# Down bias of a transformer layer added to the stored x1 in the first up projection, and relus issued behind the next unit's first copy

### What does this kernel compute?

```python
x1 = _layernorm(x + attn(x))                       # 1024 rows x 2048 per core
w_up   = dequant4bit(w_up_q, w_up_scale).T         # H = 8192
y1 = x1 @ w_up + b_up + x1 @ w_up_lora_a @ w_up_lora_b
x2 = relu(y1)
w_down = dequant4bit(w_down_q, w_down_scale).T
y2 = x2 @ w_down + b_down + x2 @ w_down_lora_a @ w_down_lora_b
out = _layernorm(x1 + y2)
```

### What was edited?

The bias is added to each of the eight 1 MB row blocks of `zd` as soon as x1 is stored there and the first unit (or, for later blocks, a later unit) of group 0 is done, in one transfer each, with rows of 8 KB in place of 2 KB. The stores of all groups come behind them; the waits for earlier stores ahead of the bias are gone, and so is the wait in `store` on x1 being stored. The relus of units n-2 (rows 2n) and n-1 (second half of rows 2n+1) are now issued behind the copy of unit n's first product.

```diff
                 k = cp_slot(F, s, r)
-                if F < 2:
-                    e.wait_ge(d_z[i], 32)
                 e.wait_ge(sem, count)
                 e.dma_start(zd[i, :, q:q + 512], s_cp[k][:, :], accum_op=ALU.add).then_inc(d_ba[k], 16)
 
+            for i in range(NT):
+                e.wait_ge(d_z[i], 32)
+                e.wait_ge(pc_12, 24 + max(i - 1, 1))
+                e.dma_start(zd[i, :, :], bd[0:1, :].to_broadcast([128, D]), accum_op=ALU.add).then_inc(d_bd, 16)
+            e.wait_ge(d_bd, 16 * NT)
             for g in range(LAST):
-                if g > 0:
-                    for k in range(8):
-                        e.wait_ge(d_ba[k], 16 * 4 * g)
-                    for n in range(8):
-                        e.wait_ge(pc_12, 24 + 8 * g + max(n, 1))
-                        for q in range(2):
-                            q0 = 1024 * (g - 1) + 512 * q
-                            e.dma_start(zd[n, :, q0:q0 + 512], bd[0:1, q0:q0 + 512].to_broadcast([128, 512]),
-                                        accum_op=ALU.add).then_inc(d_bd, 16)
-                    e.wait_ge(d_bd, 16 * 16 * g)
                 for F in (2 * g, 2 * g + 1):
...
                         if n == 0:
                             relu_b(B)
-                        elif n < 7:
-                            if n > 1:
-                                relu_a(B + n - 1)
-                                relu_b(B + n)
                         elif n == 7:
                             relu_b(B + 7)
                             relu_a(B + 6)
-                        else:
+                        elif n == 8:
                             relu_a(B + 7)
                     elif s in (1, 6):
                         chain_read(B + n, s)
-                        if (n, s) == (2, 1):
-                            relu_a(B)
-                            relu_b(B + 1)
+                        if s == 1 and n >= 2:
+                            relu_a(B + n - 2)
+                            relu_b(B + n - 1)
```

### What does the profiler show before the change?

One profiled execution on the slowest core, in us unless ns is written; L12 is line 12 of the kernel. 1 busy time (PEld: TensorE's weight loads), 2 busy tenths in 40 slices (PEclk: granted clock), 3 DMA queues, 4 the chain that ended last, 5 costly groups with the idle time before them and its releaser, 6 DMA issues.

```text
span 1500.5 us, 20480 instructions; the slowest of 8 cores (1479.6 to 1500.5 us)
## 1 busy us (share of the span) xinstructions
PE 1459.6 (97%) x6864; PEld 650.3 (43%) x6864; DVE 959.6 (64%) x1135; ACT 327.7 (22%) x521; POOL 144.7 (10%) x196
## 2 busy tenths in 40 slices
PE   6999999999999999999999989999989999999997
PEld 2444444444444444444444433444434444443443
DVE  0687643444453357889888769487876683785844
ACT  4001111222222211133321222221223221331011
POOL 1100000000000000000013210131211142000000
PEclk9999999999999999999999999999999999999999
DMA  9985659424559366543249996579775598233522
GB/s 181 169 143 85 112 86 147 82 44 75 104 99 154 56 223 177 149 109 83 76 86 168 156 92 100 71 112 151 133 101 78 85 158 128 75 99 113 215 94 85
DMA packets 93716, 174.53 MB, mean 116 GB/s; under 512 B 40240, under 2 KB 48944, under 8 KB 85424
## 3 DMA queue, kind: packets, MB, share of 16 engines
q0 software_dynamic: 27648, 85.08, 40.6%
q1 hardware_dynamic: 65392, 87.11, 20.5%
q10 hardware_dynamic: 576, 1.05, 0.3%
HBM read 174.38 MB, written 50.33 MB: 150 GB/s over the span
## 4 chain that ended last, share of the span: by engine, by line
PE 84%; DMA 6%; DVE 6%; issue 2%; ACT 1%; DVEq 0%; SPq 0%; ACTq 0%; POOL 0%; POOLq 0%
PE pb L632 37%; PE pb L809 17%; PE pb L694 7%; PE pb L711 7%; PE pb L494 7%; PE pb L830 6%; DMA s_su<-ups 3%; DMA zd<-s_cp 2%; DVE s_wu L1263 2%; DVE s_wd L1338 1%; PE pb L477 1%; PE pb L649 1%; DMA s_wf<-wq 1%; PE pb L763 0%; DMA s_pt<-s_p 0%
## 5 line engine op out<-in xcount | busy, mean ns | idle before, releaser
L632 PE MATMUL pb<-s_x1t,s_wu 128*128 128x512 f16 x768 | 177.5, 379 | 0.0
L809 PE MATMUL pb<-s_po,s_x 128*128 128x512 bf16 x768 | 170.4, 379 | 0.1
L1263 DVE SCALAR_TENSOR_TENSOR s_wu<-s_q8u,s_su 128x2048 bf16<-128x2048 int8 x64 | 144.0, 2284 | 21.2 <-DMA s_su<-ups 21.2
L632 PE MATMUL pb<-s_tf,s_su 128*128 128x512 f16 x512 | 123.5, 387 | 12.6 <-DVE s_su L1091 6.7
L809 PE MATMUL pb<-s_po,s_x2s 128*128 128x512 bf16 x576 | 126.4, 379 | 2.4 <-DVE s_cp L1327 2.3
L830 PE MATMUL pb<-s_wd,s_x 128*128 128x512 bf16 x512 | 117.9, 383 | 4.1 <-DVE s_wd L1338 4.1
L809 PEld LDWEIGHTS pb<-s_po,s_x 128*128 128x128 bf16 x768 | 74.3, 98 | 91.5 <-issue 3.2
L330 POOL DMA_DIRECT2D zd<-s_cp x96 | 83.1, 1078 | 301.3 <-DVE s_cp L1327 287.4
L632 PEld LDWEIGHTS pb<-s_x1t,s_wu 128*128 128x128 bf16 x768 | 72.8, 98 | 90.6 <-issue 6.9
L711 PE MATMUL pb<-s_wo,s_ct 128*128 128x512 bf16 x512 | 111.2, 379 | 0.0
L1028 ACT ACTIVATE s_cp<-pb 128x512 f32<-128x512 f32 x96 | 56.4, 598 | 221.7 <-PE pb L809 153.5
(11 more groups left out here) (169 smaller groups left out, 1751.9 us busy)
## 6 DMA issues: line engine op xcount, KB each, us to landing
zd<-s_cp POOLq DMA_DIRECT2D x96, 256.0 KB, 10.0
s_q8u<-upq SPq DMA_DIRECT2D x64, 256.0 KB, 4.7
s_q8w<-dnq SPq DMA_DIRECT2D x20, 512.0 KB, 7.1
s_w<-wk POOLq DMA_DIRECT2D x8, 1024.0 KB, 18.4
s_w<-xk POOLq DMA_DIRECT2D x8, 1024.0 KB, 19.9
s_w<-wv POOLq DMA_DIRECT2D x8, 1024.0 KB, 9.6
s_z<-xr SPq DMA_DIRECT2D x8, 1024.0 KB, 16.6
s_wo<-wo POOLq DMA_DIRECT2D x8, 1024.0 KB, 17.1
```

The costliest lines, as they stand in the source:

```text
L632: mm = e.matmul(out, lhs(N, s, c), rhs(N, s, c), start=(c == 0 and s in (1, 5, 2)), stop=(c == 7), skip_group_check=(s not in (1, 5, 2)))
L809: mm = e.matmul(pb[bank][:, :], down_lhs(s, c, r), po_slot(F, kind)[:, c, :], start=(c == 0 and s in (1, 2, 5)), stop=(c == 7), skip_group ...
L1263: e.scalar_tensor_tensor(s_wu[U % 3][:, u % 2, :, :], s_q8u[:, k % 2, :, :], 7.5, s_su[:, k % 2:k % 2 + 1, :].to_broadcast([128, DC, 128]) ...
```

### How fast was the old version?

| what | value |
|---|---|
| time, median of 3 (lowest to highest) | 1504.43 us (1493.77 to 1504.43) |
| profiled execution: its time, span of its slowest core (core 3) | 1502.07 us, 1500.5 us |
| spans of cores 0 to 7 | 1480.3, 1488.2, 1490.8, 1500.5, 1479.6, 1490.8, 1479.8, 1490.2 us |
| mean granted TensorE clock, cores 0 and 3 | 0.998, 0.993 |
| busy share of the span: PE, DVE, ACT, POOL | 97%, 64%, 22%, 10% |
| chain that ended last: PE, DMA, DVE | 84%, 6%, 6% |
| of it on transfers of the up scales, `s_su<-ups` | 3% |
| DVE waiting for `s_su<-ups` from 860 to 960 us, core 3 | 12.8 us in 3 waits |

### What was expected?

The prediction took TensorE to bound the kernel, idle for only a few per cent. From 1504.4 us, about 14 us less on the slowest core and 3 us more for group 0 gave 1493 us, range 1482 to 1510 us.

### Faster or slower?

New time over old: 1.0213, so slower.

The changed kernel takes 1530.63 us (median; 1528.77 to 1531.05) against 1503.86 us before: a ratio of 1.0213, 95% interval 1.0162 to 1.0265. The ratios here are taken over executions in which no die showed a lowered clock and are not simply the quotient of the two medians, which is 1.0178 here. The kernel is slower, outside the range that was forecast. All eight cores now lie close together, from 1519.1 to 1527.2 us, where before they lay between 1479.6 and 1500.5 us.

What follows compares the result with a forecast made beforehand.

Steps and rivals of the forecast that it cites:

- The time is bound by TensorE: Whole kernel: TensorE idles only a few per cent, mostly where the bias is added, in groups 1 and 2's up projections.
- About 14 us come back on the slowest core: Core 3: about 11 us from groups 1 and 2, 1 or 2 from the clock, 2 from the earlier copy.
- The 11 us: Core 3's TensorE idle time in the up projections, 6.75 us in group 1 and 4.1 us in group 2, expected back.
- The base of the sum: The time before the change, 1504.4 us, from which 14 us were taken and to which 3 us were added.
- The earlier copy of the first product: Can return part of the 5.8 us that TensorE waited for this copy, say 2 us; relus come hardly later.
- Group 0 is charged 3 us: Group 0's up projection, slowest core: 8 MB of accumulation there costs 3 us, as VectorE has little slack.
- The share of 0.33: Busy share of the transfers in group 0's up projection, behind calling the engines otherwise two thirds free.
- The strongest way to the other side: Group 0: three 1 MB transfers hold each load 20 us; some 20 us of stall replace the 14, giving 1511 us.
- the stated range: The forecast range for the changed kernel's time, 1482 to 1510 us, around 1493 us.

### Why was the prediction wrong?

The main cause of the outcome: in group 0's up projection the bias transfers, three of 1 MB released at once and each accumulating, hold up the loads of the next weights, and VectorE, which is busiest there (104.81 of 120 us in the kernel before), passes the wait on to TensorE. With them in group 0 as changed the kernel takes 1.0213 of the time of before, with the relus moved and the bias left in groups 1 and 2 0.9974, and with the relus moved and no bias transfer at all 0.9949.

- **The time is bound by TensorE, and the little that can be won sits in the up projections of groups 1 and 2.** Right. With the bias gone from there, TensorE was busy for all of the 320 us from 860 to 1180 us on core 3, at full clock.
- **About 14 us come back on the slowest core.** The mechanism held, the size was off. Leaving the bias out altogether, with the relus moved, gained 0.5% (0.34 to 0.68%), some 8 us. The 11 us were read from the worst core of one execution; other cores had lost from 0 to 9 us in group 1 and hardly anything in group 2. The base of the sum, 1504.4 us, was a high one too: the kernel before had medians of 1498.5 and 1496.0 us in the two later sets of runs.
- **The earlier copy of the first product returns some 2 us.** Borne out in direction: with the relus alone moved the kernel takes 1492.8 us, a ratio of 0.9974 (0.9954 to 0.9993), 1 to 7 us less. But the sum counted part of it twice, as the waits for this copy lie for the most part within the 11 us: on core 3 of the kernel before, 3.1 of the 4.1 us in group 2 and about 1.5 of the 6.75 us in group 1 were waits for the copy, and not for VectorE's weight sums.
- **Group 0 is charged 3 us, since rows of 8 KB are four times longer and the DMA engines are otherwise two thirds free.** This step failed. TensorE idled for 33.8 us of 140 us in group 0 on core 0, and with the slower clock behind the stalls the core was some 45 us behind (an estimate from the number of products), against the kernel with only the relus moved. The share of 0.33 is the mean of a stretch and says nothing of how long one load has to wait. A MB of accumulation took 9.3 us of all 16 DMA engines, so the three that were released together are 28 us of work, and the loads moved about one row for each row of 1.22 us of the bias (197 packets to 193 in the last 13 us of VectorE's first long wait). The up scales took 22.4 us to land (median, 665 to 725 us, core 0) where they took 2.5 us in the same stretch with the relus alone moved. And the longer rows were no help: with rows of 2 KB in the same place the time was 1524.7 us, 1.0184.
- **The strongest way to the other side, 20 us holds of each load and 1511 us.** This way said that the three transfers together hold each weight load for 20 us and that VectorE passes most of it on. It is what happened, with its mechanism, and larger: VectorE of core 0 waited 20.8 and 18.8 us for up scales and passed 15.3 us of each to TensorE, on every core it waited 39 to 40 us in all, and the lower clock behind the stalls, which this way left out, came on top with about 11 us. It counted some 20 us of stall; there were two stalls of 15.3 us. The prediction gave it no chance of its own: 1511 us is 0.4% above the time of before and just outside the stated range, and the 0.15 stood for a loss of over 1%, which is what came.

What the harm is made of, by runs that changed one thing each. The burst: with one 1 MB transfer for each finished unit instead of three at once, and so the later ones later, the kernel takes 1508.0 us, 1.0075 (1.0051 to 1.0099). The accumulation: the same bytes written plainly to another buffer give 1511.4 us, 1.0104 (1.0061 to 1.0146), about half of the loss. Which of the two is the larger the intervals don't say; the parts overlap and don't add up. The place is a part by itself: the transfers of before, 4 MB in pieces of 256 KB, give 1.0095 when they run in groups 0 and 1, and 0.9974 in groups 1 and 2, both with the relus moved. In these, the second of the two groups lost next to nothing in either place; no run shows why. That group 0 loads the raw down weights in its up projection and that VectorE is fullest there are two readings of this; no run here parts them.

### What carries over to other kernels?

Before background traffic is moved to another stage, look at the loads that it meets there and at the slack of whoever waits for them: the mean DMA share of a stage doesn't show the wait of one load behind a burst. Release such transfers one at a time (which here still left a loss, 1.0075), and count an accumulating MB by what it holds the DMA engines for, not by its bytes. A stall of the matmul engine is paid twice, once idle and once in products at the lower clock behind it: here 15.3 us of idle time, and then 6.34 us for 16 products that take 3.63 us at full clock.

### What did the runs show of the hardware?

- An accumulating write from device memory to device memory took 9.3 us of all 16 DMA engines for a MB with rows of 8 KB and 11.1 us with rows of 2 KB; the same bytes written plainly 6.1 us. A row of 8 KB took 1.22 us of one engine accumulating and 0.79 us plain.
- Two queues on the same engines moved packets about one to one in the 13 us from 690 to 703 us (193 to 197 with 8 KB rows, 490 to 497 with 2 KB rows), though 198 to 121 and 275 to 396 in the windows around it. A queue of small packets beside one of large packets then gets far less than half of the bytes: 0.14 against 1.34 MB in those 13 us.
- The same 4 MB of transfers at the same pace cost TensorE from 4 to 19 us on the cores of one execution in group 0. How long such transfers hold a load differs between cores that all run the same program: the up scales took 8.6, 11.0 and 6.5 us to land on cores 0, 2 and 5 (medians, 665 to 690 us).
